# Pairwise bilinear interactions: batch in two halves, and a quarter of the steps with the batch on the partitions

**Trace summary.** The page is one execution under the profiler, slowest core; times in us unless marked ns, Lnnn a source line. Parts: engine busy times, 40 slices in busy tenths (PEclk is TensorE's granted clock), DMA queues, the critical chain, the costliest instruction groups (busy, mean ns, idle before and its releaser), DMA issues.

```text
span 249.4 us, 3164 instructions
## 1 busy us (share of the span) xinstructions
PE 236.1 (95%) x1224; PEld 84.9 (34%) x1224; DVE 168.3 (68%) x172; ACT 17.7 (7%) x28; POOL 108.8 (44%) x118
## 2 busy tenths in 40 slices
PE   6296899999999999999999999999999998999996
PEld 6031333333333333333333333333333323333441
DVE  0566437778777778878788787778788798860121
ACT  2001000000000000000001000000100200001212
POOL 5787777777777777777777710000000000000000
PEclk9679799999999999999999999999999999999999
DMA  3696311131413131413131402020208300000000
GB/s 76 147 258 177 140 26 28 26 109 30 110 26 113 26 110 29 110 26 110 29 111 27 109 14 84 3 84 7 80 0 303 121 0 0 1 3 0 0 0 0
DMA packets 8766, 16.56 MB, mean 66 GB/s; under 512 B 2881, under 2 KB 3521, under 8 KB 8752
## 3 DMA queue, kind: packets, MB, share of 16 engines
q1 hardware_dynamic: 5168, 12.69, 15.8%
q0 software_dynamic: 3584, 3.68, 8.6%
HBM read 16.36 MB, written 0.00 MB: 66 GB/s over the span
## 4 chain that ended last, share of the span: by engine, by line
PE 85%; DMA 8%; DVE 2%; issue 2%; SPq 2%; ACT 0%; DVEq 0%
PE ps L411 45%; PE ps L424 23%; DMA emb<-in_tbl 8%; PE ps L381 4%; PE ps L393 3%; PE ps L471 3%; PE ps L451 3%; PE ps L478 3%; DVE prod L333 1%; SPq L237 1%; PE ps L484 1%; PE ps L463 0%; DVE dense_w L357 0%; DVE dense_x L357 0%; SPq L233 0%
## 5 line engine op out<-in xcount | busy, mean ns | idle before, releaser
L333 DVE TENSOR_TENSOR prod<-ps,et 128x1024 f32<-128x1024 f32 x128 | 148.3, 1218 | 38.0 <-PE ps L411 37.8
L279 POOL DMA_INDIRECT emb<-in_tbl,ids_sb x112 | 108.1, 966 | 35.3 <-issue 33.8
L411 PE MATMUL ps<-et,kw 64*128 64x512 f32 x512 | 121.8, 607 | 0.4 <-DVE prod L333 0.4
L411 PEld LDWEIGHTS ps<-et,kw 64*128 64x128 f32 x512 | 45.2, 186 | 69.3 <-issue 69.3
L424 PE MATMUL ps<-prod,sel 128*32 128x512 f32 x512 | 61.6, 598 | 0.8 <-DVE prod L333 0.8
L381 PE MATMUL ps<-et,emb 125*64 125x512 f32 x68 | 21.6, 690 | 8.4 <-DMA emb<-in_tbl 8.4
L424 PEld LDWEIGHTS ps<-prod,sel 128*32 128x32 f32 x512 | 13.4, 109 | 44.2 <-issue 25.2
L343 DVE TENSOR_SCALAR et<-pij,row_of 125x512 f32<-125x512 int32 x34 | 14.8, 497 | 18.4 <-PE ps L381 11.2
L292 ACT ACTIVATE et<-ps 128x512 f32<-128x512 f32 x16 | 9.6, 598 | 155.0 <-PE ps L393 131.2
L381 PEld LDWEIGHTS ps<-et,emb 125*64 125x64 f32 x68 | 6.8, 160 | 21.2 <-DMA emb<-in_tbl 11.4
L393 PEld LDWEIGHTS ps<-ident,emb 128*128 128x128 f32 x56 | 5.9, 140 | 10.9 <-issue 9.4
(11 more groups left out here) (24 smaller groups left out, 19.1 us busy)
## 6 DMA issues: line engine op xcount, KB each, us to landing
kw<-in_k_chunks SPq DMA_DIRECT2D x16, 512.0 KB, 3.6
emb<-in_tbl,ids_sb POOLq DMA_INDIRECT x112, 2.4
w_sb<-in_w SPq DMA_DIRECT2D x2, 512.0 KB, 6.5
pij<-in_ids_t SPq DMA_DIRECT2D x2, 500.0 KB
emb<-in_tbl SPq DMA_DIRECT2D x3, 250.0 KB
w_sb<-in_w_t SPq DMA_DIRECT2D x1, 512.0 KB, 4.3
emb<-in_tbl SPq DMA_DIRECT2D x1, 312.5 KB
w1d_raw<-in_w_dense SPq DMA_DIRECT2D x1, 256.0 KB, 6.4
```

The costliest lines, as they stand in the source:

```text
L279: pool.indirect_dma_start(emb[:, bt, f * D:(f + 1) * D], None, tables[f], bass.IndirectOffsetOnAxis(ids_sb[:, f, bt:bt + 1].bitcast(U32), ...
L333: nc.vector.tensor_tensor(prod[:, k % PROD_SLOTS, :, :], t_banks(k), p_i, ALU.mult).then_inc(prod_ready, 1)
L411: last = nc.tensor.matmul(t_banks(k)[:, jj, :], kw[own, c, at * P:(at + 1) * P], et[own, places[jj], :], start=True, stop=True)
```

**Old kernel.**

| what | before |
|---|---|
| time, median of 3 runs (range) | 250.61 us (250.52 to 251.17) |
| the profiled execution: time / span | 251.21 us / 249.4 us |
| TensorE busy (share of the span) | 236.1 us (95%) |
| VectorE busy | 168.3 us (68%) |
| GpSimd busy | 108.8 us (44%) |
| ScalarE busy | 17.7 us (7%) |
| mean granted TensorE clock | 0.979 |

**Computes.**

```python
e = jnp.stack([tbl_0[ids[:, 0]], ..., tbl_31[ids[:, 31]]], axis=1)      # 512 x 32 x 64
rows, cols = np.triu_indices(32, k=1)
p = e[:, rows, :]
q = e[:, cols, :]
pij = jnp.einsum('bpe,dpe,bpd->bp', p, kernel, q)                       # kernel: 64 x 496 x 64
z = pij @ W.T + b                                                       # W: 256 x 496
h = jnp.concatenate([z, dense_ctx], axis=1)                             # 512 x 272
h = jnp.maximum(h @ W_top1 + b_top1, 0.0)                               # 272 x 512
h = jnp.maximum(h @ W_top2 + b_top2, 0.0)                               # 512 x 256
y = h @ W_top3                                                          # 256 x 1
```

**Change tried.** The one-hot lookups are gone: all 32 fields are gathered, first for the first 256 samples, then for the others. The 64 steps of a half take two couples m at a time, at 256 columns each, so that a step's two banks hold two groups of 256 columns (four matrix multiplications in place of two). In 16 of the 64 steps of a half ("rows") the operands change places: the embeddings of 128 samples are the stationary matrix and the kernel blocks of four couples m move, so that the samples lie on the partitions; VectorE multiplies with the embeddings as gathered, and ScalarE sums each 64 columns of the product with one accumulating activation, 16 in a step. These steps are left out of the sums on TensorE; their results are transposed into `pij` once in each half. The dense layers of the first half run in between the first steps of the second.

```diff
-ORDER = (0, 2, 3, 1) + tuple(range(4, COUPLES))
-LOOKUP_PLACES = (0, 3)
+HALVES = 2
+HB = BATCH // HALVES
+HBT = BT // HALVES
+CHUNK_LEAD = 12
+ROW_BLOCKS = ((4, 0), (7, 0), (9, 0), (10, 1), (12, 0), (13, 0), (14, 0), (15, 0))
+ROW_SLOTS = 2
+ROW_PARTS = 4
...
+def half_steps():
+    steps, at = [], 0
+    for a in range(QUADS):
+        for n in range(4 * a, 4 * a + 4):
+            for b in range(a):
+                if (n, b) in ROW_BLOCKS:
+                    steps += [("rows", n, 4 * b, at, bt) for bt in range(HBT)]
+                else:
+                    steps += [("pair", n, 4 * b + 2 * part, at + 2 * part, 0) for part in range(2)]
+                at += 4
+            if n % 4 >= 2:
+                steps.append(("pair", n, 4 * a, at, 0))
+                at += 2
+        steps += [("singles", 4 * a + 3, 4 * a, at, 0), ("diags", 4 * a + 3, 4 * a, at + 2, 0)]
+        at += 4
+    return steps
...
 def make_plan():
...
+    for h in range(HALVES):
+        base = h * N_STEPS
+        for b in range(SUMS):
+            end = base + SUMMED[SUM_STEPS * (b + 1) - 1]
+            if h < HALVES - 1 or b < SUMS - 1:
+                due(end + SUM_LAG, "sums", h, b)
+        for i in BY_ROWS:
+            start = base + i + (1 if STEPS[i][4] == 0 else ROW_PARTS)
+            for q in range(ROW_PARTS):
+                due(min(start + q, base + N_STEPS - 1), "reduce", h, i, q)
+        due(base + N_STEPS - 1, "rows_out", h)
+        if h < HALVES - 1:
+            end = base + N_STEPS - 1 + SUM_LAG
+            due(end + 1, "z_early", h)
+            due(end + 1, "z_late", h)
+            due(end + 3, "h1", h, 0)
+            due(end + 4, "h1", h, 1)
+            due(end + 6, "h2", h)
+            due(end + 8, "y", h)
...
         # GpSimd
-            for c in range(LOOKED_UP, COUPLES):
...
+            for h in range(HALVES):
+                for c in range(COUPLES):
+                    for bt in range(h * HBT, (h + 1) * HBT):
+                        for f in (2 * c, 2 * c + 1):
+                            pool.indirect_dma_start(
+                                emb[:, bt, f * D:(f + 1) * D], None, tables[f],
+                                bass.IndirectOffsetOnAxis(ids_sb[:, f, bt:bt + 1].bitcast(U32), 0),
+                            ).then_inc(gathered[h][c], 16)
         # ScalarE
+                elif kind == "reduce":
+                    i, q = item[2:]
+                    r = h * len(BY_ROWS) + BY_ROWS.index(i)
+                    beta, bt = divmod(BY_ROWS.index(i), HBT)
+                    act.wait_ge(prod_ready, h * N_STEPS + i + 1)
+                    for x in range(q * 16 // ROW_PARTS, (q + 1) * 16 // ROW_PARTS):
+                        pairs = row_prod[:, r % ROW_SLOTS, x // 8, x % 8 * D:(x % 8 + 1) * D]
+                        row = 16 * beta + x
+                        last = nc.scalar.activation(pairs, pairs, ACT.Copy,
+                                                    accum_out=row_sums[:, h * HBT + bt, row:row + 1])
+                    if q == ROW_PARTS - 1:
+                        last.then_inc(rows_reduced, 1)
         # VectorE, multiply
+                if kind == "rows":
+                    r = h * len(BY_ROWS) + BY_ROWS.index(i)
+                    if r >= ROW_SLOTS:
+                        dve.wait_ge(rows_reduced, r - ROW_SLOTS + 1)
+                    e = emb[:, h * HBT + bt, 2 * m * D:2 * (m + 4) * D].unsqueeze(1).broadcast_to([P, 2, 8 * D])
+                    nc.vector.tensor_tensor(row_prod[:, r % ROW_SLOTS, :, :], t, e, ALU.mult).then_inc(prod_ready, 1)
+                    return
         # TensorE, contract
+                if kind == "rows":
+                    tile = slice((h * HBT + bt) * P, (h * HBT + bt + 1) * P)
+                    for jj in range(2):
+                        own = slice(jj * D, (jj + 1) * D)
+                        last = nc.tensor.matmul(t[:, jj, :], et[own, n, tile], kw[own, at * P:(at + 4) * P],
+                                                start=True, stop=True)
                 else:
-                for jj in range(2):
-                    own = slice(jj * D, (jj + 1) * D)
-                    last = nc.tensor.matmul(t_banks(k)[:, jj, :], kw[own, c, at * P:(at + 1) * P],
-                                            et[own, places[jj], :], start=True, stop=True)
+                    for x, (m, n) in enumerate(groups):
+                        for jj in range(2):
+                            own = slice(jj * D, (jj + 1) * D)
+                            right = (m, n)[jj] if kind == "diags" else n
+                            last = nc.tensor.matmul(t[:, jj, x * HB:(x + 1) * HB],
+                                                    kw[own, (at + x) * P:(at + x + 1) * P],
+                                                    et[own, right, cols(h)], start=True, stop=True)
                 last.then_inc(t_ready, 1)
```

More of the change, by code:

```diff
@@ L45 @@
 PROD_SLOTS = 8
-HEAD_STEPS = 3
-ONEHOT_SLOTS = 8
 STRIP = 32
[L49 to L53, removed]
-def make_plan():
[L58 to L69, removed]
@@ new lines, with due @@
+STEPS = half_steps()
+N_STEPS = len(STEPS)
+SUMMED = [i for i, s in enumerate(STEPS) if s[0] != "rows"]
+BY_ROWS = [i for i, s in enumerate(STEPS) if s[0] == "rows"]
+SUMS = len(SUMMED) // SUM_STEPS
+FILLS = -(-len(SUMMED) // FILL_STEPS)
+SUM_CHUNKS = 2 * FILLS
+ROW_CHUNKS = len(ROW_BLOCKS) * 16 // P
+W_CHUNKS = SUM_CHUNKS + ROW_CHUNKS
+def make_plan():
+    first = {}
+    for i, (kind, n, m, at, bt) in enumerate(STEPS):
+        for c in ((n,) if kind in ("pair", "rows") and n >= 4 else range(n + 1)):
+            first.setdefault(c, i)
+    plan = []
+    after = {}
+    def due(step, *item):
+        after.setdefault(step, []).append(item)
+    for h in range(HALVES):
[18 more added lines that the diff above has]
+    for h in range(HALVES):
+        for i in range(N_STEPS):
+            plan += [("couple", h, c) for c in range(COUPLES) if max(first[c] - (1 if c < 8 else 2), 0) == i]
+            plan.append(("step", h, i))
+            plan += after.get(h * N_STEPS + i, [])
+    last = HALVES - 1
+    plan += [("z_early", last), ("sums", last, SUMS - 1), ("z_late", last), ("h1", last, 0), ("h1", last, 1),
+             ("h2", last), ("y", last)]
+    return plan
@@ new lines, with completes_fill, fill_taken @@
+PLAN = make_plan()
+SLOT_USES = [item for item in PLAN if item[0] in ("step", "z_early", "h1", "h2", "y")]
+TP_USES = [item for item in PLAN if item[0] in ("couple", "rows_out")]
+def completes_fill(b):
+    steps = SUM_STEPS * (b + 1)
+    return steps % FILL_STEPS == 0 or b == SUMS - 1
+PIJ_ORDER = [item for item in PLAN if item[0] == "rows_out" or item[0] == "sums" and completes_fill(item[2])]
+def fill_taken(h, f):
+    last = min(FILL_STEPS * (f + 1) // SUM_STEPS, SUMS) - 1
+    return PIJ_ORDER.index(("sums", h, last)) + 1
@@ L121, in slot_pairs, with groups_of @@
-def slot_pairs():
-    rows = [PAIRS] * (FILLS * P)
-    for k, (kind, m, n) in enumerate(STEPS):
+def groups_of(step):
+    kind, n, m, at, bt = step
+    if kind == "pair":
+        return [(m, n), (m + 1, n)]
+    if kind == "rows":
+        return [(m + x, n) for x in range(4)]
+    return [(m, m + 1), (m + 2, m + 3)]
+def chunk_weights(k):
+    out = np.zeros((P, CHUNKS * CHUNK_COLS), k.dtype)
+    for step in STEPS:
+        for x, (m, n) in enumerate(groups_of(step)):
+            at = (step[3] + x) * P
+            for jj in range(2):
+                rows = slice(jj * D, (jj + 1) * D)
+                if step[0] == "diags":
+                    f = 2 * (m, n)[jj]
+                    if jj == 0:
+                        out[rows, at + D:at + P] = kernel_block(k, f + 1, f)
+                    else:
+                        out[rows, at:at + D] = kernel_block(k, f, f + 1)
+                else:
+                    for half in range(2):
+                        out[rows, at + half * D:at + (half + 1) * D] = kernel_block(k, 2 * m + half, 2 * n + jj)
+    return out.reshape(P, CHUNKS, CHUNK_COLS).transpose(1, 0, 2)
@@ new lines, in slot_pairs @@
+def slot_pairs():
+    rows = [PAIRS] * (W_CHUNKS * P)
+    for s, i in enumerate(SUMMED):
+        fill, at = divmod(s, FILL_STEPS)
+        for x, (m, n) in enumerate(groups_of(STEPS[i])):
+            for jj in range(2):
+                row = (2 * fill + x) * P + STRIP * (2 * (s % 2) + jj) + 2 * (at // 2)
+                if STEPS[i][0] == "diags":
+                    f = 2 * (m, n)[jj]
+                    rows[row + 1 - jj] = pair_index(f, f + 1)
+                else:
+                    for half in range(2):
+                        rows[row + half] = pair_index(2 * m + half, 2 * n + jj)
+    for beta, i in enumerate(BY_ROWS[::HBT]):
@@ L125, in slot_pairs @@
         for jj in range(2):
-            tile = 2 * k + jj
-            row = tile // FILL_TILES * P + STRIP * (tile % 4) + 2 * (tile % FILL_TILES // 4)
-            if kind == "group":
+            for x, (m, n) in enumerate(groups_of(STEPS[i])):
```

(233 more changed lines are left out.)

277 lines of the change are left out of this document (83 added, 194 removed).

**Predicted.** TensorE was taken to bound the old kernel. After a gather-fed start to 46 us: steps 153, transposes 10, first-half dense layers 13, tail 18, making 240 us; some 4 us of waits gave 244 us, range 236 to 261.

**Effect.** The edit cost 3.0% of the run time.

| what | before | after |
|---|---|---|
| time, median (range) | 250.9 us (250.5 to 251.5) | 258.8 us (257.9 to 262.4) |
| ratio after to before, 95% interval | | 1.030 (1.026 to 1.035) |
| the profiled execution: time / span | 251.2 / 249.4 us | 257.9 / 256.1 us |
| TensorE busy | 236.1 us | 219.8 us |
| TensorE idle (span less busy) | 13.3 us | 36.3 us |

The change made the kernel 3% slower, by 7.9 us. Of the four executions after the change, the one of 262.4 us was a slow one at a lower granted clock (0.921) and is left out of the ratio. In the profiled executions TensorE was relieved of 16.3 us, and its idle time grew by 23.0 us; that is the 6.7 us by which the spans differ.

The account below looks back on a forecast made before the run.

Parts of the forecast that it names:

- The step that failed: ScalarE's row sums: 512 pieces of 64 columns at 250 to 300 ns each, which would keep the forecast sum.
- The slower end: ScalarE at 0.42 us a piece needs 215 us plus 20; later steps wait for product buffers, 260 us; slower had chance 0.34.
- The start: Before 46 us, 128 gathers feed everything, one per 1.27 us; couple 7 lands at about 45 us, only 11 steps done.
- Contractions of 256 columns: On TensorE, splitting 512 columns doubles weight loads, 186 ns each, two at a time; they should just fit behind 0.21 us streams.
- The pace of 1.31 us a step: TensorE from 46 us: 0.95 us contraction plus 0.36 sums a step; 117 steps are 153 us.
- 176 of work and 4 of waits: From 46 us: steps 153 us, transposes 10, first half's dense layers 13; some 4 us of waits around the middle layers.
- The tail: The last half's end of the kernel: about 18 us, against 28 us before.
- The lookups' 21.6 us: TensorE's work on all lookups, which the change removes; they had covered the start.
- their 15 us of saved sums: The change takes a quarter of the sums from TensorE, 15 us.

**Why the prediction was wrong.**

The prediction was 244 us, faster than before, and 258.8 us were measured, slower. Point by point:

- *The main cause.* The row steps' second multiplication on VectorE had to wait for a product buffer that ScalarE had not emptied, in six places, 17.7 us in all, and TensorE idled 7.4 us of them. With a third product buffer, and ScalarE's program otherwise as it was, the time fell from 258.8 to 251.3 us, level with the kernel before (ratio 1.000, 0.997 to 1.003). The buffer came free late because of the order of ScalarE's program, far more than of its rate: the last pieces of an old product (a piece is the sum over 64 columns) stand behind the first pieces of the next product, and once in a half behind a copy that waits for TensorE. With the old pieces alone put first, at the same rate, the wait fell from 17.7 to 4.3 us and the time to 253.8 us (250.3 to 255.2). No run changed the rate, so how much a faster ScalarE would have given stays open.
- *The step that failed* was the one on ScalarE, which sums the row steps' products in 512 pieces of 64 columns. It was costed as time per piece: 250 to 300 ns expected, harmless, and 420 ns as the way to lose. With a cheap piece the sum put the wait for product buffers at nothing; it was 17.7 us on VectorE, and 7.5 us of time. The piece was no surprise: 512 pieces with their readings made ScalarE busy for 123.8 us (146.8 less the 23.0 us of a kernel without row steps), 242 ns each. The Trainium skill, page "ScalarE: Activation LUTs", section "What ACT_TABLE_LOAD costs", gives 186 ns plus 0.833 ns per column for an activation with immediate scale and bias, which is an estimate of 239 ns for 64 columns; the trace agrees, with 242 ns for the activation. But the sum looked at ScalarE's total work and not at the order in which it does it. The slower end was seen, through later steps that wait for buffers, but for a piece of 0.42 us, which did not occur. That its time, 260 us, came close is luck.
- *The start was nearly right.* The forecast had 11 steps done at 46 us, held back by gathers. VectorE began the eleventh step's product at 45.89 us, so 10 were done.
- *Contractions of 256 columns were right.* Doubled weight loads were to fit behind the streams of columns. Four steps in a run take TensorE 3.65 us after the change and 3.63 us before.
- *The pace of 1.31 us a step was right* where nothing waits: 1.30 us with the third buffer.
- *A second miss of some 7 us* remains when the buffer wait is gone: 251.3 us, not 244. From 46 us to the end of the last contraction the forecast had 180 us, 176 of work and 4 of waits. With the third buffer this stretch took 184.2 us, ending at 230.2: TensorE was idle for 6.0 us of it and busy for 178.2, and some 2.3 us of the busy time are work at half the clock behind the boundary of the halves (16 contractions in 3.79 us against 2.00, 16 sums in 2.45 against 1.93). So the work was sized rightly, and the waits were put too low. The tail took 19.4 us, not 18. And the sum ran on the span's scale, while the time is 1.8 us longer than the span. Of the idle time 2.2 us stand at the boundary, where four transposes run one by one through a single bank behind ScalarE's copies; with these couples transposed earlier the ratio to the kernel before went from 1.000 to 0.993 (0.989 to 0.997). Another 3.1 us are two waits, one in each half, for a couple whose copy stands behind pieces on ScalarE (seen in the trace, not tried alone).
- *Why so much relief brought no gain.* With the batch in two halves and no row steps, TensorE's work was 12.0 us less than before (224.1 against 236.1), its idle time 11.5 us more (24.8 against 13.3), and the time 251.9 us. The lookups' 21.6 us had filled time in which the gathers were under way; without them TensorE waits 18.5 us for gathers there, against 8.4 us for tables before. Removing them, together with the split into halves, thus moved little; neither was tried alone. The forecast had this in its start; the row steps would have had to bring the gain, and of their 15 us of saved sums even the kernel with the third buffer keeps almost nothing: 251.3 against 251.9 us. Its contractions took 7.0 us longer on TensorE, and TensorE was idle for 6.6 us more; why the contractions took longer was not tested.

**What to carry to other kernels.**

When work moves to an engine that was idle, cost its program order as well as its rate: for every buffer, write down which instruction frees it, and what stands ahead of that instruction on its engine and waits for something newer. An engine can be 57% busy, fast enough per piece, and still hold up the others, if its queue is interleaved by when work falls due and not by what it releases. And of a wait on an engine that is not the bottleneck, only a part costs time: VectorE waited 17.7 us here, and without that wait 7.5 us came back. Look for that part in the whole idle time of the bottleneck, and not before one group: TensorE's 7.4 us of idle time before the contractions went, but 3.3 us came back before others.

**What the runs showed of the hardware.**

An accumulating activation is two instructions in the trace, the activation (242 ns for 64 columns) and a reading of the accumulator (189 ns); they overlap so far that a pair costs 242 ns of ScalarE's time, no more than the activation's own length. What 64 columns take without the accumulator no run shows.

TensorE's granted clock fell in places from full speed to half, 2.4 to 1.2 GHz, when TensorE had been kept waiting, but not after every such wait. With the third buffer, the stretch from 120 to 130 us, which holds the transposes of the boundary, was granted 0.66 of full speed (the third number from the end of a row; ahead of it stand the busy times of TensorE, its weight loads, VectorE, ScalarE and GpSimd):

```profile
110.00:120.00 10.00, 9.77 (x78) 5.91 (x74) 9.00 (x9) 9.20 (x70) 7.56 (x9) 1.00 0.14 26
120.00:130.00 10.00, 7.98 (x40) 4.05 (x40) 4.94 (x5) 1.72 (x5) 7.56 (x9) 0.66 0.13 28
130.00:140.00 10.00, 10.00 (x57) 7.60 (x54) 3.58 (x3) 2.29 (x5) 7.56 (x9) 1.00 0.13 26
```

The 16 matrix multiplications at 124.09 us took 3.79 us there, against 2.00 us elsewhere in the same trace. With only ScalarE's order changed the same four transposes, with the same waits, left the clock at 1.00, and the 16 matrix multiplications behind them took 2.00 us:

```profile
120.00:130.00 10.00, 7.74 (x56) 4.44 (x55) 6.35 (x6) 2.52 (x6) 7.56 (x9) 1.00 0.15 28
```

```profile
123.62 0.41 PE L467 MATMUL ps<-ident,emb 128*128 128x128 f32 x2 [0.56 <-ACT et L337]
123.95 2.00 PE L499 MATMUL ps<-et,kw 64*128 64x256 f32 x16
```

So a gap of this kind cost its own length, and in one of two traces some 1.8 us behind it. At the start, between 20 and 30 us, the clock after the change was 0.53, and cost little: the chain of waits runs through the gathers there.
